# Layer 0 of a graph network: where a position's sixteen bins stand among its matmuls

## The edit

All 12 bins up to the last high stand beside the highs; two more stand in front of the fourth low pair, and two behind the last low pair. Before, 11 stood beside the highs, and five of the seven low pairs had one bin in front. The number of matmuls, their shapes and operands, and the orders of the other engines stay.

```diff
     FIRST_BINS = 2
 
-    def bins_at(slot):
-        return FIRST_BINS + 1 + slot * (PER_WINDOW - FIRST_BINS) // (CHUNK + CHUNK // 2)
+    BESIDE_HIGHS = 12
+    BEFORE_LOW_PAIR = {3: 14, 7: 16}
+
+    def bins_by_high(i):
+        return min(BESIDE_HIGHS, FIRST_BINS + 1 + i * (BESIDE_HIGHS - FIRST_BINS) // CHUNK)
...
                         for i in range(CHUNK):
-                            bins_until(bins_at(i))
+                            bins_until(bins_by_high(i))
                             chunk_high(0, t, i)
...
-                    for first in range(0, CHUNK, 2):
-                        bins_until(bins_at(CHUNK + first // 2))
+                    for pair in range(CHUNK // 2):
+                        bins_until(BEFORE_LOW_PAIR.get(pair, 0))
                         if has_chunk:
-                            chunk_low(0, t, first, first + 2)
+                            chunk_low(0, t, 2 * pair, 2 * pair + 2)
                     bins_until(PER_WINDOW)
```

## The computation

```python
def conv(h, W, b):                                  # layers 0 to 2
    m = jnp.concatenate([h[dst], h[src], edge_attr], axis=1) @ W + b
    return jax.ops.segment_sum(m, dst, num_segments=n_nodes)
...
def _gcn_conv(x, W, b, src, dst, norm, n_nodes):    # layers 3 and 4
    h = x @ W
    msgs = h[src] * norm[:, None]
    out = jax.ops.segment_sum(msgs, dst, num_segments=n_nodes)
    return out + b
```

## Where the time went without the edit

| | before |
|---|---|
| median of 3 runs | 4436.6 us (4434.75 to 4439.04) |
| the profiled execution | 4445.02 us, span 4443.2 us |
| TensorE matmul busy | 4204.8 us (95%) |
| VectorE busy | 2192.2 us (49%) |
| ScalarE busy | 1272.3 us (29%) |
| GpSimd busy | 2773.1 us (62%) |
| bins on TensorE (`pair<-work`, L1704) | 2240, 699.7 us busy, 337 ns mean |
| casts of bin pairs on ScalarE (L923) | 1120, 892.8 us busy, 814 ns mean |

### Profiler output for the unedited kernel

One profiled execution on the slowest core, in us unless ns is written; L12 is line 12 of the kernel. 1 busy time (PEld: TensorE's weight loads), 2 busy tenths in 40 slices (PEclk: granted clock), 3 DMA queues, 4 the chain that ended last, 5 costly groups with the idle time before them and its releaser, 6 DMA issues.

```text
span 4443.2 us, 78111 instructions
## 1 busy us (share of the span) xinstructions
PE 4204.8 (95%) x29527; PEld 2088.0 (47%) x29528; DVE 2192.2 (49%) x5162; ACT 1272.3 (29%) x1979; POOL 2773.1 (62%) x2739
## 2 busy tenths in 40 slices
PE   1499999999999999999999999999999999999999
PEld 0244444444444445555445455444555545545554
DVE  5588888878888512222215555553223232333333
ACT  1677777677777500000001111110000000000000
POOL 0476666666565137777747777663777774777774
PEclk9799999999999999999999999999999999999999
DMA  4466666666666687777797777778777779767775
GB/s 58 118 195 203 195 208 201 196 199 203 200 198 195 194 242 214 219 213 210 208 252 206 206 209 213 208 217 228 217 213 211 217 213 260 203 199 208 208 205 152
DMA packets 1001672, 900.99 MB, mean 203 GB/s; under 512 B 271620, under 2 KB 945456, under 8 KB 1001201
## 3 DMA queue, kind: packets, MB, share of 16 engines
q1 hardware_dynamic: 870544, 741.36, 55.5%
q0 software_dynamic: 74880, 115.33, 10.1%
q10 hardware_dynamic: 55874, 39.22, 3.2%
HBM read 742.55 MB, written 153.10 MB: 202 GB/s over the span
## 4 chain that ended last, share of the span: by engine, by line
PE 77%; POOL 9%; issue 5%; DVE 4%; DMA 3%; ACT 1%; SPq 1%; ACTq 0%; DVEq 0%; POOLq 0%
PE dense_sum L1713 21%; PE pair L1713 13%; PE dense_sum L1744 13%; PE pair L1704 9%; POOL row_parts L672 8%; PE pair L1744 7%; PE window L1537 2%; PE window L1543 2%; PE conv L1625 1%; PE conv L1628 1%; PE pair L1625 1%; PE pair L1543 1%; DMA row_parts<-table_a,index_held 1%; PE window L1548 1%; DMA index_held<-in_src_dram 1%
## 5 line engine op out<-in xcount | busy, mean ns | idle before, releaser
L1713 PE MATMUL dense_sum<-counts,parts 128*128 128x448 fp8e4 x5880 | 1356.7, 354 | 8.6 <-DMA counts<-matrix 6.1
L672 POOL DMA_INDIRECT row_parts<-table_a,index_held x928 | 970.8, 1046 | 501.7 <-issue 287.5
L672 POOL DMA_INDIRECT row_parts<-table_b,index_held x928 | 966.6, 1042 | 477.1 <-issue 368.8
L923 ACT CAST counts<-pair 128x784 fp8e4<-128x784 f32 x1120 | 892.8, 814 | 310.1 <-PE pair L1704 276.1
L1713 PEld LDWEIGHTS dense_sum<-counts,parts 128*128 128x128 bf16 x5880 | 554.4, 98 | 538.4 <-issue 101.5
L1713 PE MATMUL pair<-counts,parts 128*128 128x448 fp8e4 x3920 | 790.0, 353 | 0.0
L1419 DVE TENSOR_SCALAR work<-iota_x,work 128x392 bf16<-128x392 f16 x2240 | 651.2, 341 | 196.7 <-PE pair L1704 193.5
L1744 PE MATMUL dense_sum<-counts,parts 128*64 128x448 fp8e4 x5880 | 737.7, 361 | 0.0
L1704 PE MATMUL pair<-work 128*128 128x392 bf16 x2240 | 699.7, 337 | 31.0 <-ACT counts L923 14.3
L721 POOL DMA_INDIRECT row_parts<-table_x,index_held x464 | 524.9, 1131 | 127.0 <-issue 122.8
L1713 PEld LDWEIGHTS pair<-counts,parts 128*128 128x128 bf16 x3920 | 363.1, 98 | 405.7 <-issue 91.2
(11 more groups left out here) (201 smaller groups left out, 2848.4 us busy)
## 6 DMA issues: line engine op xcount, KB each, us to landing
counts<-matrix SPq DMA_DIRECT2D x700, 784.0 KB
matrix<-counts SPq DMA_DIRECT2D x140, 784.0 KB, 3.9
row_parts<-table_a,index_held POOLq DMA_INDIRECT x928
row_parts<-table_b,index_held POOLq DMA_INDIRECT x928
work<-deg_dram ACTq DMA_DIRECT2D x56, 224.0 KB
work<-dinv_dram ACTq DMA_DIRECT2D x56, 224.0 KB
edge_in<-in_edge_attr_dram SPq DMA_DIRECT2D x195, 64.0 KB
table_a<-turned_parts SPq DMA_DIRECT2D x56, 168.0 KB
```

The lines of the kernel that those rows point to most:

```text
L672: pool.indirect_dma_start(out=row_parts[:, k, j, :], out_offset=None, in_=tables[layer], in_offset=bass.IndirectOffsetOnAxis(ap=of_tile(j) ...
L923: act.copy(to[:, :, :, i, :], pair_bank[number % 2][:, :, 0:COLUMNS].rearrange("p i (b c) -> p i b c", c=SPAN), saturate=False).then_inc(S ...
L1713: pe.matmul(dense_of(layer, batch), parts[:, c * CHUNK + i, 0:2 * D], counts_of(slot, i), start=first, stop=False)
```

## Measured

New time over old: 0.9866, so faster.

| | before | after |
|---|---|---|
| median | 4437.8 us (4434.75 to 4447.94, 4 runs) | 4379.8 us (4376.55 to 4381.41, 4 runs) |
| ratio to before, 95% interval | | 0.9866 (0.985 to 0.9881) |
| the profiled execution | 4445.02 us, span 4443.2 us | 4376.55 us, span 4374.7 us |
| TensorE matmul busy | 4204.8 us | 4139.7 us |

The change takes 58.0 us off (4437.8 - 4379.8).

A forecast was written before the change was run, and what follows sets the result against it. TensorE's own order was taken to bound layer 0 (busy 297 of 300 us). Visits saved, 56 us and about 14 us, less some 8 us of waits, left about 63 us off: 4374 us, range 4358 to 4402.

The forecast's parts named there:

- The price of a visit: On TensorE in layer 0: a visit to the 64-wide lows costs about 0.21 us beyond its matmuls.
- The count: In layer 0: two visits fewer in some 130 positions, 56 us, plus a third in about every second, 14 us more.
- a third visit: Where a 128-wide node stage step already separates lows from edge sums, another visit goes: about 14 us more off.
- The term that was right in kind and wrong in place: Five bins and two pairs beside the highs come closer, so short waits for ScalarE's evictions give back some 8 us.
- that cover: At a batch's end the last two bins give the dense add a little cover; no size given.
- The way to the other side: Two PSUM banks for pairs: eviction waits of 0.5 to 0.6 us a position, VectorE's bins in bursts; about 4450 us; slower 0.03.
- none of it is returned by later layers: After layer 0: the later layers give back nothing of the gain of about 63 us.

## Looking back

### Why the prediction was right

The prediction was 4374 us within 4358 to 4402; the measured time is 4379.8 us, 58.0 us off where about 63 were forecast.

*The main cause: TensorE changes between 128-wide and 64-wide matmuls less often.* In layer 0 TensorE is busy 99% of the time (297 of 300 us) and sets the pace. Its *lows* are 64 wide, its *highs* and the *bins* (the matmuls that build the count matrix) 128 wide; a *visit* is one unbroken run of 64-wide matmuls. Before the change, single bins cut the seven pairs of lows of a *position* (14 highs, 14 lows and 16 bins) into five visits; after it there are two, and the 64-wide edge sums make a third. The trace counts 728 changes from wide to narrow before and 426 after. With five visits put back, and the other twelve bins left where the change put them, the kernel took 4443.3 us, 1.0003 (0.9994 to 1.0013) of the time before: nothing of the gain was left. And in the kernel before with its order untouched, making just the four bins among the lows 64 wide (and leaving out the counts of their other 64 lanes) took 82.7 us off.

*The price of a visit, taken as 0.21 us from starts in the timeline, held as a mean and was a little low where it can be read alone.* 60.1 us came off the stretch of the bins and 2.1 us of waits came back: 62.2 us for 302 visits, 0.21 us each. Where 64-wide sums follow the lows directly (87 positions), two visits fewer are worth 0.48 us (2.925 to 2.444), 0.24 us each. The Trainium skill has a rule that fits, in "TensorEngine Tiling (Array Packing)", Key Properties: changing the tiling mode, not merely the tile, drains TensorE. The traces agree that the change is what costs: a bin in front of a low costs 0.10 us more than one in front of a high (0.27 against 0.17 us), the way out about 0.11 us, and a 64-wide bin among lows nothing more (0.17 us, the mean of four); that the cost is a drain no run here shows.

*The count was too high.* Two visits a position were forecast (56 us), and a third in about every second position (14 us), where a step of the node stage stands between lows and edge sums: 2.5 a position. The trace has 2.3, a third visit in one position of three. And the third was worth little. In 27 of these positions the step's own matmuls have tiles of 64x112 or 49x128, and a 128-wide bin in front of them takes 0.26 us, as in front of a low: the bins that now stand there pay for a change of shape too. The way from the first low to the step fell from 3.02 to 2.45 us, 0.10 us more than two visits give. In 15 others a convolution follows, which waits 8.4 us in all where it waited 2.6, and the way to it is 3.4 us shorter for all 15 together, where two visits each would have given 7.

*The term that was right in kind and wrong in place: some 8 us of new waits, laid to ScalarE's evictions because bins come closer together.* Waits of bins for evictions rose by 0.7 us only (0.5 to 1.2). The new waits are those of the convolutions of the node stage (1.9 to 7.6 us) and of bins for VectorE (3.5 to 4.5 us). Against them the wait for a batch's dense add all but vanished (5.3 to 0.2 us), since two bins and the edge sums now cover it: with these two bins back among the lows it was 5.3 us again. The prediction had named that cover without a number. The sum of TensorE's waits rose by 2.1 us.

*That the sum came so near is in part luck.* The third visits were put some 11 us too high (14 against about 3) and the waits for evictions some 7 us too high (8 against 0.7), the one adding to the forecast gain, the other taking from it.

*The way to the other side, that with only two PSUM tiles for pairs of bins there would be waits of 0.5 to 0.6 us a position for evictions and bursts of bins, did not come true.* Even with four bins in a row, in front of the fourth low pair, bins waited 4.4 us for evictions in the 1150 us looked at, and the kernel took 4372.8 us, ratio 0.9851 (0.9835 to 0.9868).

*That none of it is returned by later layers* held within what single profiles tell: behind the last bin the spans have 2924.0 us before (4443.2 - 1519.2) and 2916.1 us after (4374.7 - 1458.6). The kernel with five visits put back, which gained nothing, has 2916.7 us there (4431.2 - 1514.5), so these 8 us are no part of the gain.

What stays open: whether the 0.10 us on the way in and 0.11 us on the way out are the array running empty, or the weight load, of 0.10 to 0.11 us, that doesn't go ahead. At each change of width load and matmul start together, which fits both; no run parted them. What the convolutions of the node stage wait for isn't named by the profile ("issue") and wasn't tried.

### What to carry to other kernels

Where TensorE is full, count its changes of tile shape, those to the shapes of small steps too, and price them by the distance between starts on either side of a change, not by busy time: the busy share stayed at 99% while 5.5% more matmuls went through. Fill work for another PSUM tile cost only its own time between matmuls of its own width (0.17 us a bin here), so interleave it there and gather what must cross into few blocks; here two bins at a time, or four, waited 1.2 and 4.4 us in all for ScalarE to clear the two PSUM tiles. Each visit saved brings the next engine nearer: the step from 426 to 338 changes of width came with some 13 us of new waits and shortened the bins' stretch by 9.5 us only.

### What was not expected of the hardware

The change of width shows in the record of the weight loads. Between 128-wide matmuls a load starts under the matmul before (694.01 for 694.18), at a change it starts with its own matmul (694.46 and 694.46). In these runs the change alone decides it, not other weights, another PSUM tile or another data type: bf16 bins between fp8 highs cost 0.17 us each, and bins narrowed to 64 columns of weights cost 0.17 us each between lows, as the mean of four. Such a narrow bin and a low can even start at the same time (702.33 both).
